# Loads of contexts, masks and weights issued by ScalarE in place of SyncE in a chain of attention layers

## What was changed

All steps CL, ML, FL, WL and WX of both groups leave SyncE's list and are set into ScalarE's list; their code is moved with its waits, and `sp` becomes `act` in it. That is 39 transfers: 27 in group L0 (FL 2, ML 16, CL 6, WL 2, WX 1) and 12 in group L2 (CL 6, WL 6). SyncE keeps KD, QD, KR and QR, in the same order. The transfers of the opening stage and of the experts' stage stay where they were. Sizes, buffers and semaphores are the same, and so is the order of all other steps.

```diff
     "L0": {
-        "sp": """FL0.1 QD0.0 KD0.0 ML0.4 QR0.0 KR0.0 QD0.1 CL0.2 ML0.5 KD0.1 QR0.1 KR0.1 QD0.2 CL0.3 KD0.2 QR0.2 KR0.2
...
+        "sp": """QD0.0 KD0.0 QR0.0 KR0.0 QD0.1 KD0.1 QR0.1 KR0.1 QD0.2 KD0.2 QR0.2 KR0.2 QD0.3 KD0.3 QR0.3 KR0.3 KD0.4
...
-        "act": """W0.0 XT0.0 QH0.0 K0.0 K1.0 XT0.1 V0.0 V1.0 V2.0 XT0.2 QH0.1 K0.1 K1.1 QH0.2 V0.1 V1.1 V2.1 XT0.3 NMS0.0
...
+        "act": """FL0.1 W0.0 XT0.0 QH0.0 K0.0 K1.0 XT0.1 V0.0 ML0.4 V1.0 V2.0 XT0.2 QH0.1 K0.1 K1.1 CL0.2 ML0.5 QH0.2 V0.1
...
     "L2": {
-        "sp": """CL0.2 CL0.3 KD0.0 WL0.4 QD0.0 KR0.0 QR0.0 KD0.1 WL1.4 QD0.1 KR0.1 QR0.1 WL0.8 QD0.2 KD0.2 QR0.2 KR0.2
...
+        "sp": """KD0.0 QD0.0 KR0.0 QR0.0 KD0.1 QD0.1 KR0.1 QR0.1 QD0.2 KD0.2 QR0.2 KR0.2 QD0.3 KD0.3 QR0.3 KR0.3 KD0.8
...
+        "act": """CL0.2 V0.0 CL0.3 C0.1 XT0.0 V1.0 C1.1 C2.1 V2.0 WL0.4 QH0.0 C0.2 C1.2 K0.1 XT0.1 W0.4 K1.1 V0.1 C2.2 V1.1
+            W1.4 WL1.4 XT0.2 QH0.1 K0.2 C0.3 W2.4 W3.4 K1.2 V2.1 WL0.8 XT0.3 NMS0.0 T0.0 QH0.2 T1.0 T2.0 T3.0 NMS1.0
...
+            T10.13 T11.13 W0.16 NMS0.14 AV0.13 T0.14 T1.14 W1.16 AV1.13 T2.14 T3.14 V0.15 WL1.16 NMS1.14 T4.14 T5.14
...
         @block.sync
         def _(sp):
             for st, k, un in order_of(group, "sp"):
                 y, before = un.layer, un.back(2)
-                if st == "CL":
...
-                    load_context(sp, t, m, sg, un.n, un.par, y.ctx_ln)
-                elif st == "ML":
...
-                elif st in ("KD", "QD"):
+                if st in ("KD", "QD"):
...
         @block.scalar
...
-                if st == "W" and y.ffn:
+                if st == "CL":
+
+                    free = un.same_buffer(lambda z: z.cross)
+                    if free:
+                        act.wait_ge(*sg.after("cxn" if free.layer.ctx_ln else "c_lo", free))
+                    load_context(act, t, m, sg, un.n, un.par, y.ctx_ln)
+                elif st == "ML":
+
+                    free = un.same_buffer(lambda z: z.in_mask)
+                    if free:
+                        act.wait_ge(*sg.after("m_off", free))
+                        act.wait_ge(*sg.after("m_bias", free))
+                    act.dma_start(mi[:, un.par, 0:y.KEYS], t["mask" + y.name][un.n])\
+                      .then_inc(sg[f"mask_in{un.par}"], 16)
+                    act.dma_start(miT[0:y.KS, un.par, 0:y.NK, :],
+                                 t["maskT" + y.name][un.n].rearrange("(k p) q -> p k q", p=y.KS))\
+                      .then_inc(sg[f"mask_in{un.par}"], 16)
+                elif st == "FL":
+
+                    for which in ("w1", "w2"):
+                        act.dma_start(m[which + "f"][:, :, :], t["ffn_" + which][0])\
+                          .then_inc(sg[which + "_in"], 16)
+                elif st == "WL":
+
+                    if k:
+                        act.wait_ge(*sg.after("fw_lo", un, 2))
+                        act.wait_ge(*sg.after("b_psum", un))
...
+                    if y.ffn:
...
+                    else:
+                        act.dma_start(m["w"][:, :, :, :], t["attn_w"][y.index]).then_inc(sg["w_in"], 16)
+                elif st == "WX":
+
+                    act.wait_ge(*sg.after("w_lo", un))
+                    act.dma_start(m["w"][:, :, :, :], t["attn_w"][y.index + 1]).then_inc(sg["w_in"], 16)
+                elif st == "W" and y.ffn:
```

More of the change, by code:

```diff
@@ L506 @@
     "L0": {
-        "sp": """FL0.1 QD0.0 KD0.0 ML0.4 QR0.0 KR0.0 QD0.1 CL0.2 ML0.5 KD0.1 QR0.1 KR0.1 QD0.2 CL0.3 KD0.2 QR0.2 KR0.2
-            WL0.4 QD0.3 KD0.3 QR0.3 KR0.3 KD0.4 CL0.8 QD0.4 ML0.6 KR0.4 CL0.9 QR0.4 QD0.5 KD0.5 QR0.5 KR0.5 ML0.7
-            ML0.8 WL0.8 KD0.6 QD0.6 KR0.6 QR0.6 ML0.9 KD0.7 QD0.7 KR0.7 QR0.7 KD0.8 CL0.10 KR0.8 QD0.8 ML0.10 QR0.8
-            KD0.9 QD0.9 KR0.9 QR0.9 KD0.10 CL0.11 KR0.10 QD0.10 ML0.11 QR0.10 KD0.11 KR0.11 QD0.11 QR0.11 WX0.8""",
+        "sp": """QD0.0 KD0.0 QR0.0 KR0.0 QD0.1 KD0.1 QR0.1 KR0.1 QD0.2 KD0.2 QR0.2 KR0.2 QD0.3 KD0.3 QR0.3 KR0.3 KD0.4
+            QD0.4 KR0.4 QR0.4 QD0.5 KD0.5 QR0.5 KR0.5 KD0.6 QD0.6 KR0.6 QR0.6 KD0.7 QD0.7 KR0.7 QR0.7 KD0.8 KR0.8
+            QD0.8 QR0.8 KD0.9 QD0.9 KR0.9 QR0.9 KD0.10 KR0.10 QD0.10 QR0.10 KD0.11 KR0.11 QD0.11 QR0.11""",
         "pool": """VC0.0 CS0.1 CS0.2 STAT0.0 STAT0.1 CS0.3 STAT0.2 STAT0.3 STAT0.4 STAT0.5 RT0.0 RT0.1 RT0.2 STAT0.6 RT0.3
@@ new lines @@
+        "act": """FL0.1 W0.0 XT0.0 QH0.0 K0.0 K1.0 XT0.1 V0.0 ML0.4 V1.0 V2.0 XT0.2 QH0.1 K0.1 K1.1 CL0.2 ML0.5 QH0.2 V0.1
+            V1.1 V2.1 XT0.3 NMS0.0 K0.2 CL0.3 T0.0 T1.0 T2.0 T3.0 T4.0 T5.0 K1.2 NMS1.0 AV0.0 T6.0 T7.0 T8.0 T9.0
+            T10.0 T11.0 NMS0.1 AV1.0 WL0.4 V0.2 T0.1 T1.1 T2.1 T3.1 V1.2 V2.2 QH0.3 K0.3 K1.3 NMS1.1 T4.1 T5.1 T6.1
+            T7.1 OT0.0 T8.1 T9.1 T10.1 W0.4 T11.1 AV0.1 AV1.1 NMS0.2 V0.3 XT0.4 T0.2 W1.4 W2.4 V1.3 V2.3 OT0.1 K0.4
+            NMS1.2 T1.2 CL0.8 T2.2 T3.2 T4.2 T5.2 T6.2 ML0.6 T7.2 T8.2 T9.2 T10.2 T11.2 CL0.9 AV0.2 NMS0.3 V0.4 AV1.2
+            XT0.5 T0.3 T1.3 T2.3 T3.3 T4.3 OT0.2 K0.5 NMS1.3 T5.3 T6.3 T7.3 T8.3 T9.3 T10.3 T11.3 NMS0.4 AV0.3 AV1.3
+            ML0.7 T0.4 NMS1.4 T1.4 OT0.3 V0.5 XT0.6 T2.4 ML0.8 W3.4 T3.4 AV0.4 WL0.8 AV1.4 K0.6 NMS0.5 T0.5 T1.5 OT0.4
+            NMS1.5 XT0.7 V0.6 T2.5 ML0.9 K0.7 T3.5 AV0.5 AV1.5 W0.8 W1.8 W2.8 XT0.8 NMS0.6 V0.7 T0.6 K0.8 K1.8 T1.6
+            OT0.5 NMS1.6 CL0.10 T2.6 T3.6 AV0.6 AV1.6 V0.8 V1.8 V2.8 NMS0.7 K0.9 K1.9 ML0.10 OT0.6 T0.7 T1.7 NMS1.7
+            XT0.9 AV0.7 T2.7 T3.7 AV1.7 V0.9 V1.9 V2.9 K0.10 NMS0.8 OT0.7 T0.8 T1.8 T2.8 K1.10 T3.8 T4.8 NMS1.8 CL0.11
+            T5.8 T6.8 T7.8 T8.8 T9.8 XT0.10 W3.8 T10.8 AV0.8 NMS0.9 T11.8 ML0.11 T0.9 T1.9 V0.10 V1.10 AV1.8 T2.9 T3.9
+            K0.11 V2.10 K1.11 NMS1.9 T4.9 T5.9 T6.9 T7.9 T8.9 T9.9 AV0.9 T10.9 XT0.11 T11.9 AV1.9 NMS0.10 OT0.8 T0.10
+            T1.10 T2.10 V0.11 WX0.8 T3.10 T4.10 NMS1.10 T5.10 T6.10 V1.11 T7.10 T8.10 T9.10 V2.11 T10.10 T11.10
@@ L576 @@
     "L2": {
-        "sp": """CL0.2 CL0.3 KD0.0 WL0.4 QD0.0 KR0.0 QR0.0 KD0.1 WL1.4 QD0.1 KR0.1 QR0.1 WL0.8 QD0.2 KD0.2 QR0.2 KR0.2
-            QD0.3 KD0.3 QR0.3 KR0.3 CL0.12 CL0.13 WL0.12 KD0.8 QD0.8 KR0.8 QR0.8 KD0.9 QD0.9 KR0.9 QR0.9 KD0.10
-            QD0.10 KR0.10 QR0.10 QD0.11 KD0.11 QR0.11 KR0.11 CL0.14 KD0.12 QD0.12 KR0.12 QR0.12 QD0.13 KD0.13 QR0.13
-            KR0.13 CL0.15 KD0.14 QD0.14 KR0.14 QR0.14 WL0.16 QD0.15 KD0.15 QR0.15 KR0.15 WL1.16""",
+        "sp": """KD0.0 QD0.0 KR0.0 QR0.0 KD0.1 QD0.1 KR0.1 QR0.1 QD0.2 KD0.2 QR0.2 KR0.2 QD0.3 KD0.3 QR0.3 KR0.3 KD0.8
+            QD0.8 KR0.8 QR0.8 KD0.9 QD0.9 KR0.9 QR0.9 KD0.10 QD0.10 KR0.10 QR0.10 QD0.11 KD0.11 QR0.11 KR0.11 KD0.12
+            QD0.12 KR0.12 QR0.12 QD0.13 KD0.13 QR0.13 KR0.13 KD0.14 QD0.14 KR0.14 QR0.14 QD0.15 KD0.15 QR0.15 KR0.15""",
         "pool": """CS0.1 CS0.2 VC0.0 STAT0.0 STAT0.1 STAT0.2 CS0.3 RT0.0 RT0.1 RT0.2 STAT0.3 STAT0.4 STAT0.5 STAT0.6 RT0.3
@@ L584 @@
             STAT0.18 STAT0.19""",
[L585 to L602, removed]
@@ new lines @@
+        "act": """CL0.2 V0.0 CL0.3 C0.1 XT0.0 V1.0 C1.1 C2.1 V2.0 WL0.4 QH0.0 C0.2 C1.2 K0.1 XT0.1 W0.4 K1.1 V0.1 C2.2 V1.1
+            W1.4 WL1.4 XT0.2 QH0.1 K0.2 C0.3 W2.4 W3.4 K1.2 V2.1 WL0.8 XT0.3 NMS0.0 T0.0 QH0.2 T1.0 T2.0 T3.0 NMS1.0
+            T4.0 T5.0 T6.0 T7.0 T8.0 T9.0 T10.0 T11.0 C1.3 C2.3 AV0.0 AV1.0 V0.2 V1.2 NMS0.1 QH0.3 V2.2 T0.1 T1.1 T2.1
+            OT0.0 K0.3 K1.3 T3.1 T4.1 T5.1 NMS1.1 T6.1 T7.1 T8.1 T9.1 T10.1 T11.1 NMS0.2 CL0.12 CL0.13 T0.2 W0.8 AV0.1
+            AV1.1 T1.2 T2.2 V0.3 V1.3 T3.2 V2.3 T4.2 NMS1.2 T5.2 T6.2 T7.2 OT0.1 T8.2 T9.2 NMS0.3 T10.2 W1.8 T11.2
+            XT0.4 T0.3 AV0.2 T1.3 AV1.2 T2.3 T3.3 T4.3 HS0.4 NMS1.3 OT0.2 T5.3 HS1.4 T6.3 T7.3 AV0.3 T8.3 T9.3 T10.3
+            T11.3 XT0.5 AV1.3 G0.4 G1.4 OT0.3 HS0.5 HS1.5 XT0.6 W2.8 W3.8 G0.5 G1.5 HS0.6 HS1.6 XT0.7 G0.6 G1.6 WL0.12
+            XT0.8 HS0.7 HS1.7 K0.8 QH0.8 XT0.9 V0.8 K0.9 G0.7 V0.9 G1.7 QH0.9 XT0.10 K0.10 NMS0.8 QH0.10 T0.8 T1.8
+            NMS1.8 NMS0.9 T2.8 AV0.8 T3.8 XT0.11 T0.9 V0.10 NMS1.9 T1.9 AV1.8 QH0.11 T2.9 W0.12 K0.11 T3.9 OT0.8 AV0.9
+            W1.12 V0.11 AV1.9 W2.12 CL0.14 NMS0.10 OT0.9 K0.12 K1.12 T0.10 T1.10 XT0.12 NMS1.10 QH0.12 T2.10 T3.10
+            NMS0.11 V0.12 V1.12 AV0.10 AV1.10 XT0.13 V2.12 QH0.13 OT0.10 T0.11 T1.11 K0.13 K1.13 NMS1.11 AV0.11 T2.11
+            T3.11 AV1.11 V0.13 CL0.15 V1.13 V2.13 NMS0.12 OT0.11 T0.12 T1.12 T2.12 T3.12 XT0.14 K0.14 K1.14 T4.12
+            NMS1.12 T5.12 T6.12 QH0.14 T7.12 T8.12 W3.12 T9.12 T10.12 AV0.12 T11.12 XT0.15 V0.14 AV1.12 V1.14 NMS0.13
+            WL0.16 T0.13 QH0.15 V2.14 T1.13 T2.13 K0.15 K1.15 NMS1.13 OT0.12 T3.13 T4.13 T5.13 T6.13 T7.13 T8.13 T9.13
+            T10.13 T11.13 W0.16 NMS0.14 AV0.13 T0.14 T1.14 W1.16 AV1.13 T2.14 T3.14 V0.15 WL1.16 NMS1.14 T4.14 T5.14
+            V1.15 T6.14 T7.14 T8.14 OT0.13 XT0.16 T9.14 V2.15 AV0.14 T10.14 T11.14 W2.16 HS0.16 NMS0.15 W3.16 T0.15
+            T1.15 T2.15 AV1.14 T3.15 T4.15 NMS1.15 T5.15 T6.15 T7.15 T8.15 T9.15 T10.15 T11.15 HS1.16 OT0.14 AV0.15
```

(26 more changed lines are left out.)

## What the kernel has to compute

```
x = x + attention(LN(x), context)             # L0, ternary weights, biases
x = x + attention(RMS(x), x, mask)            # L1S
x = x + attention(RMS(x), context, mask)      # L1C
x = x + shared FFN + gated sum of 8 expert FFNs   # RMS(x)
x = x + attention(LN(x), LN(context))         # L2
x = x + FFN(LN(x))                            # F2, 256 -> 1024 -> 256, GELU
x = x + attention(LN(x), x, causal)           # L3S
x = x + attention(LN(x), context)             # L3C
x = x + FFN(LN(x))                            # F3
```

## The kernel as it stood

| quantity | before |
|---|---|
| median of 3 runs | 774.86 us |
| profiled execution | 770.58 us |
| span of the core in the profile | 768.6 us |
| TensorE matmul busy | 672.9 us (88%) |
| VectorE busy | 489.6 us (64%) |
| ScalarE busy | 418.1 us (54%) |
| GpSimd busy | 95.6 us (12%) |
| queue that carries SyncE's transfers (q1) | 108.77 MB, 48.0% of 16 engines' span |
| queue q10 | 1.77 MB, 0.9% |

### Profiler output for the unedited kernel

The page is one execution under the profiler, slowest core; times in us unless marked ns, Lnnn a source line. Parts: engine busy times, 40 slices in busy tenths (PEclk is TensorE's granted clock), DMA queues, the critical chain, the costliest instruction groups (busy, mean ns, idle before and its releaser), DMA issues. The chain is left out here.

```text
span 768.6 us, 14809 instructions; the slowest of 8 cores (758.6 to 768.6 us)
## 1 busy us (share of the span) xinstructions
PE 672.9 (88%) x5440; PEld 585.1 (76%) x5440; DVE 489.6 (64%) x1267; ACT 418.1 (54%) x856; POOL 95.6 (12%) x141
## 2 busy tenths in 40 slices
PE   0468889888999799999999996879899899899996
PEld 0466778777777688988888896868678887787886
DVE  2537586678777566777787664384665546768653
ACT  1226667453656565555556562354676466557763
POOL 3211200124110100000000001031002112211020
PEclk9999899999999879999999999669999999999999
DMA  7597756778852034333333003875500666858100
GB/s 187 162 259 226 230 167 146 196 185 240 243 192 80 19 133 165 91 115 113 96 118 120 33 1 117 242 232 180 205 2 1 175 139 190 277 180 259 58 1 25
DMA packets 90103, 111.48 MB, mean 145 GB/s; under 512 B 65528, under 2 KB 82288, under 8 KB 84464
## 3 DMA queue, kind: packets, MB, share of 16 engines
q1 hardware_dynamic: 89072, 108.77, 48.0%
q10 hardware_dynamic: 960, 1.77, 0.9%
HBM read 80.34 MB, written 30.95 MB: 145 GB/s over the span
## 5 line engine op out<-in xcount | busy, mean ns | idle before, releaser
L1450 PE MATMUL psum<-kS,qS 128*112 128x376 f32 (+1 forms) x384 | 113.2, 368 | 17.3 <-DMA kS<-k_scratch 3.8
L1476 PE MATMUL psum<-qS,kS 128*125 128x224 f32 (+1 forms) x448 | 92.2, 310 | 10.3 <-ACT qS L1095 3.1
L1476 PEld LDWEIGHTS psum<-qS,kS 128*125 128x125 f32 (+1 forms) x448 | 72.9, 198 | 24.3 <-ACT L0P L1082 5.8
L1450 PEld LDWEIGHTS psum<-kS,qS 128*112 128x112 f32 x384 | 60.4, 187 | 38.4 <-DVE L2mx L1220 12.0
L1220 DVE TENSOR_REDUCE L2mx<-psum 112x1 f32<-112x375 f32 x128 | 66.1, 544 | 35.2 <-PE psum L1450 33.3
L1082 ACT ACTIVATE L2P<-psum 125x448 f32<-125x448 f32 (+1 forms) x112 | 57.0, 544 | 27.9 <-PE psum L1476 22.5
L1082 ACT ACTIVATE L0P<-psum 125x448 f32<-125x448 f32 (+1 forms) x112 | 58.3, 544 | 25.4 <-PE psum L1482 15.9
L1644 ACT ACTIVATE MOEhH<-MOEhf 128x448 fp32r<-128x448 f32 x72 | 41.1, 573 | 52.8 <-PE psum L199 51.0
L1770 DVE TENSOR_TENSOR MOEhL<-MOEhf,MOEhH 128x448 fp32r<-128x448 f32 x72 | 44.3, 620 | 31.5 <-ACT MOEhH L1644 30.5
L1216 DVE CUSTOM_DVE_ANT_0 L0junk<-psum,L0mb 112x112 f32<-112x112 f32 (+1 forms) x128 | 47.1, 407 | 15.4 <-PE psum L1450 14.7
L1635 ACT ACTIVATE MOEhf<-psum 128x448 f32<-128x448 f32 x72 | 38.2, 542 | 20.3 <-PE psum L199 15.7
(11 more groups left out here) (309 smaller groups left out, 1871.0 us busy)
## 6 DMA issues: line engine op xcount, KB each, us to landing
kS<-k_scratch SPq DMA_DIRECT2D x16, 1504.0 KB, 8.1
qS<-q_scratch SPq DMA_DIRECT2D x48, 224.0 KB, 5.4
w1f<-ffn_w_dram SPq DMA_DIRECT2D x9, 1024.0 KB, 9.2
w2f<-ffn_w_dram SPq DMA_DIRECT2D x9, 1024.0 KB, 6.3
k_scratch<-w2Hodd SPq DMA_DIRECT2D x24, 376.0 KB, 3.7
k_scratch<-w2Lodd SPq DMA_DIRECT2D x24, 376.0 KB, 4.4
attn_w<-attn_w_dram SPq DMA_DIRECT2D x5, 1024.0 KB, 7.0
ctx<-ctxT_dram SPq DMA_DIRECT2D x12, 375.0 KB
```

The source lines that it names most:

```text
L1450: ins = pe.matmul(PS[0:S, 2 + k % 2, n * y.KP:(n + 1) * y.KP], qS[:, un.par, h // 2, h % 2, :], kS[:, un.par, h // 2, 0:y.KP], start=n == ...
L1476: ins = pe.matmul(PS[0:y.KS, k % 2, 2 * S * n:2 * S * (n + 1)], kS[:, un.par, j, kt * y.KS:(kt + 1) * y.KS], qS[:, un.par, j, :, :], start ...
```

## Measured

Run time went up by 1.6%.

The changed kernel takes 788.2 us (median of 15 runs) beside 774.86 us before (median of 15 runs); the ratio of the runs that the comparison uses is 1.0158, with a 95% interval of 1.0125 to 1.0191. It is slower, by about 12 us.

What follows compares the result with a forecast made beforehand. The prediction took TensorE, busy 88% of the span, to bound the kernel. It summed 774.9 + 3.5 (ScalarE's issues) - 2.5 (SyncE's relief) to about 776 us, with 767 to 785 us as the range.

Steps and rivals of the forecast that it cites:

- ScalarE's side: ScalarE's order: 39 issues entering it take about 17.5 us, a fifth of them estimated to reach TensorE, +3.5 us.
- SyncE's relief: SyncE's list, attention stages: no loads issued between the hops, so a small gain, estimated at 2.5 us.
- The moved waits for split weights and bias columns: ScalarE's list, second F2 load and F3's: waits look free, falling into gaps of 4.87 and 2.75 us.
- The way to the other side: Attention stages: two queues bring kS and qS sooner, about 765 us; chance of faster by over 1% is 0.2.
- The sum: Whole kernel: 774.9 + 3.5 - 2.5 = about 776 us, range 767 to 785 us.

## Review

### Why the prediction was wrong

The main cause of the 12 us is that the loads (contexts, masks, weights) left the queue in which the scratch transfers go that turn queries and keys round. In one queue the order of SyncE's list was also the order in which the transfers were served; in two they share the 16 transfer engines, and the one that a compute engine is waiting for lands later. It is seen best at the start of the second attention group, as means over the cores. The context that VectorE waits for came 8.6 us after its issue in place of 5.8 us, beside 1.1 MB of keys that nobody needed yet, and the first write of queries came 13.7 us after that issue in place of 10.9 us. With the first two contexts given back to SyncE the context came after 5.7 us and the queries after 10.2 us. With the keys held back until the context was in, the context came after 6.1 us from ScalarE's queue, and the queries after 11.9 us.

Point by point:

- ScalarE's side was forecast at +3.5 us, from 39 issues of 0.45 us of which a fifth reach TensorE. The issue time was right (most took 0.32 to 0.47 us, all 0.27 to 0.75 us), the share was not: with ScalarE issuing 39 tiny stand-ins at the same places behind the same waits, and SyncE keeping the real loads, the kernel took 1.0009 times the time before (0.9972 to 1.0047), and 0.7 us more as a mean over the cores.
- SyncE's relief was forecast at -2.5 us. This is the step that failed, in its sign. It counted the loads in SyncE's list as time ahead of the scratch transfers, and not as transfers that are served somewhere else afterwards. In its place the loads in the other queue cost about 11.6 us: 12.3 us for the whole change less the 0.7 us of the stand-ins, as means over the cores. TensorE's wait for qS, the queries read back, which was to shrink, grew in the first attention group from 2.2 to 5.1 us. Contexts alone in ScalarE's queue cost 5.8 us, weights alone 2.9 us and masks alone 5.9 us as means over the cores, all three together 12.3 us.
- The moved waits for split weights and bias columns were called free. Nearly so: the issues behind them fall into gaps of 4.9 and 4.3 us in which ScalarE waits for TensorE, and end 0.12 and 0.05 us before its next instruction.
- The way to the other side was named as two queues side by side bringing the keys and queries sooner, with 765 us. It is the same mechanism with the opposite sign. The profile before had the evidence: on its slowest core the writes of one unit's keys, at 164.17 us, had the context of a later unit behind them, at 165.71 us. A load that stands behind the scratch transfer in the one queue can't disturb it, and in a second queue it can. From those writes to their read it then took 7.4 us in place of 5.65 us, as means over the cores.
- The sum, 776 us with 767 to 785 us, had no term for it, and the 788.2 us lie outside.

That two queues share the engines is also what the Trainium skill says, "DMA: Bandwidth & Descriptors", section "Queues, rings and completion order": each transfer engine takes turns between the queues that have work, packet by packet. By that rule a context beside the keys is served in turns with them and lands later, and the traces agree: 8.6 us with the keys beside it, 6.1 us with the keys held back, both from ScalarE's queue and as means over the cores. The Trainium skill, same page, section "Issuing engines are not separate DMA queues", says that starting transfers from several engines saves only the time of issuing them; here the saving was not visible, and the kernel took 1.0158 times the time before.

Part of the loss is TensorE's clock. At the start of the second attention group, on the slowest cores, twelve matmuls that took 1.36 us before (478.74 to 480.10 us, after 2.74 us of idle time) took 2.58 us (486.49 to 489.07 us, after 4.69 us of idle time). From the context's issue to the first write of queries these two cores differ by 3.0 us: 3.4 us for the later context and 1.2 us for the matmuls at the lower clock, less 1.6 us that VectorE lost before, beside a GpSimd instruction, and did not lose now. As means over the cores the granted clock from the first write of keys to the first write of queries fell from 0.80 to 0.70. From the start of the first to the start of the last of these matmuls it took 2.1 us in place of 1.4 us as means (1.24 to 2.36 us before, on the seven cores that show such a wait, and 1.43 to 2.37 us now), so on average this is 0.7 us and not the 1.2 us of the two cores shown. Over the whole kernel, in the profiled executions, 9.0 of 16.1 us are matmuls that took longer and 7.1 us are idle time; over all cores and runs the mean granted clock fell from 0.944 to 0.937.

Left open: of the waits only 2.8 us at the start of the second attention group and 2.9 us at qS in the first are placed in the traces, and the placing in the first group rests on single profiles, which can be several microseconds off there. Where most of the masks' 5.9 us lies is not known. They are 1.7 MB in all, against 11 MB of weights that cost half as much, so it does not go by bytes. The loads also start at other moments than before, since each now waits for its place in ScalarE's list; no run had the same loads in ScalarE's queue at other places, so what the places cost is not told apart from the second queue as such.

### What to carry to other kernels

A queue that carries both urgent scratch transfers and loads is also a schedule: before moving the loads to a second queue, list for each of them which transfer stood ahead of it or behind it and who was waiting for which. Count the issuing engine's time last; here 39 issues in an engine that is busy 54% of the span cost 0.7 us as a mean over the cores. If loads must move, keep the order at the places where someone waits. To tell the cost of issuing from the cost of the traffic, issue tiny stand-ins at the same places and leave the real loads where they were. And when a stretch is compared between two kernels, start it at an event that the change does not move: here the first write of keys itself had moved by 1.5 us.

### What the runs showed of the hardware that was not expected

- A 375 KB load that was taken up 5.8 us after its issue with 1.1 MB of writes behind it in its own queue took 8.6 us when these writes were started within 0.02 us in the other queue, and 6.1 us when they were held back (means of eight cores). The writes came in sooner: on the slowest cores after 4.2 us, in place of 5.4 us behind two such loads.
- With the keys held back and only these loads in flight, the 16 transfer engines were 0.33 busy and moved 107 GB/s (484.0 to 487.5 us on the slowest core); in the changed kernel they were 0.86 busy and moved 280 GB/s with the keys beside the loads (476.5 to 479.5 us), and 0.34 busy with 120 GB/s afterwards (480.0 to 483.0 us). So a load of this form (125 partitions) by itself leaves most of the engines' time unused.
- A stand-in of 1 KB (8 bytes in each of 128 partitions) from ScalarE's queue landed 3.7 to 4.5 us after its issue, as the medians of the cores in the first 255 us, and 39 of them cost 0.7 us in total: small transfers take long among others without costing much.
- VectorE's two instructions on the context (125 x 256 each) took 2.1 to 2.6 us on the four cores of the kernel before on which a GpSimd instruction of 1.6 to 1.7 us ran beside them, and 0.74 us on two cores on which it came later.
